# A graph network on one core: the building turn reordered, evictions by three banks, stores by nine squares

## The edit

In building, ScalarE takes the square root ahead of the second half of the evictions and copies the first-layer sum `acc0` to `hT` in the same turn, behind the row sums. Squares are evicted by nine sets a block (eight of three banks, one of one), the sets alternate between the two bank groups from block to block, and `acc0` lies in columns 375 to 499 of a bank whose first 375 hold a square. The similarity rows are stored in units of nine squares out of four slots, ahead of the attribute load of the turn. The load of `x` for the first layer (`x0`) goes to the ring's last buffer as soon as the attributes are used up, the first three pieces are loaded before all rows have landed, TensorE reads `over_n` ahead of its last first-layer sum, and the second part of the edges is loaded and prepared later.

```diff
-SETS = 10
-FIVES = 5
-SLOTS_S = 7
+SETS = 9
+UNIT = 9
+UNITS = 3
+SLOTS_S = 4
 RING = 4
-EARLY = 2
+EARLY = 3
...
-        ring = at(P_RING, [RING, 3200])
+        ring = at(P_RING, [RING, 3200])[:, ::-1, :]
+        x0 = at(P_RING, [NB, D], F32, B)
...
-        st_s = [at(A_STS + n * GB * B, [GB, B]) for n in range(SLOTS_S)]
+        st_s = [at(A_STS + n * UNIT * B, [UNIT, B]) for n in range(SLOTS_S)]
...
-        acc0 = bank_sets[1][:, 2, 0:B]
+        acc0 = bank_sets[1][:, 2, 3 * B:4 * B]
...
             for i in range(FIRST, LAST):
+                b = i - 3
+                if 0 <= b < NB:
+                    for k in range(UNITS):
+                        sp.wait_ge(S["set_out"], 2 * (SETS * b + 3 * k + 3))
+                        u, lo, hi = b * UNITS + k, k * UNIT, min(NB, k * UNIT + UNIT)
+                        sp.dma_start(dense_b[SIM][b][:, lo * B:hi * B], st_s[u % SLOTS_S][:, 0:hi - lo, :].rearrange("p s n -> p (s n)"))\
+                            .then_inc(sim_out[u % SLOTS_S], 16)
+                    for m in range(2):
+                        sp.dma_start(dense_b[m][b], st_c[b % 2][:, m, :, :].rearrange("p s n -> p (s n)")).then_inc(row_out[b % 2], 16)
                 n = i + 4
...
-                if n == 1:
+                if n == 2:
+                    edges(0)
+                if n == 3:
                     sp.dma_start(xa[0:B, :, :], x.rearrange("(b p) d -> p b d", p=B)).then_inc(S["ld_x"], 16)
...
+                if n == 4:
+                    edges(1)
+                    edges(2)
+                if n == 5:
+                    edges(3)
+                if n == NC:
                     sp.wait_ge(S["dots_done"], 2 * NC)
...
+                    sp.dma_start(x0[:, :, :], x.rearrange("(b p) d -> p b d", p=B)).then_inc(S["ld_x0"], 16)
+                if n == NC + 3:
+                    sp.wait_ge(S["routed"], NC)
+                    load(0, 0, 0)
             for k in range(SLOTS_S):
-                sp.wait_ge(sim_out[k], 16 * len(range(k, NB * FIVES, SLOTS_S)))
+                sp.wait_ge(sim_out[k], 16 * len(range(k, NB * UNITS, SLOTS_S)))
+            load(0, 0, 1)
+            load(0, 0, 2)
             for k in range(2):
                 sp.wait_ge(row_out[k], 32 * len(range(k, NB, 2)))
             sp.sem_inc(S["built"], 1)
-            sp.wait_ge(S["l0_done"], NB)
-            sp.dma_start(xb[0:B, :, :], x.rearrange("(b p) d -> p b d", p=B)).then_inc(S["ld_x0"], 16)
-            for k in range(EARLY):
-                load(0, 0, k)
...
             def evict(b, sets):
                 if sets[0] == 0 and b >= 2:
                     act.wait_ge(row_out[b % 2], 32 * (b // 2))
-                    act.wait_ge(S["l0_done"], b - 1)
                 for k in sets:
-                    u, part = b * FIVES + k // 2, slice(3 * (k % 2), 3 + 2 * (k % 2))
+                    u, lo, hi = b * UNITS + k // 3, 3 * k, min(NB, 3 * k + 3)
...
             for i in range(FIRST, LAST):
-                if 0 <= i - 3 < NB:
-                    evict(i - 3, range(5, SETS))
                 n = i + 1
                 if 0 <= n < NC:
...
                     nc.scalar.activation(normr[:, n % 2, 0:JS[n]], norm2[:, n % 2, 0:JS[n]], ACT.Sqrt).then_inc(S["norm_out"], 1)
+                if 0 <= i - 3 < NB:
+                    evict(i - 3, range(5, SETS))
...
-                    if b >= 2:
-                        act.wait_ge(S["l0_done"], b - 1)
-                        nc.scalar.copy(hT[:, (b - 2) * B:(b - 1) * B], acc0).then_inc(S["h_out"], 1)
...
+                b = i - 3
+                if 0 <= b < NB:
+                    act.wait_ge(S["l0_done"], b + 1)
+                    nc.scalar.copy(hT[:, b * B:(b + 1) * B], acc0).then_inc(S["h_out"], 1)
                 if 0 <= i - 2 < NB:
                     evict(i - 2, range(0, 5))
...
                         if bank == 0 and turn >= 2:
                             pe.wait_ge(S["set_out"], 2 * (turn - 1))
-                        to = bank_sets[half][:, bank, :]
+                        if bank == 2 and s < 6 and turn % 2 and b:
+                            pe.wait_ge(S["h_out"], b)
+                        to = bank_sets[turn % 2][:, bank, :]
...
+                if i - 3 == NB - 1:
+                    pe.wait_ge(S["nov_ready"], 1)
+                    over_n = pe.value_load(nov_i[0:1, 0:1], min_val=0, max_val=E)
                 if 0 <= i - 3 < NB:
                     first_layer(i - 3)
...
-            pe.wait_ge(S["set_out"], 2 * SETS * NB)
-            pe.wait_ge(S["nov_ready"], 1)
-            over_n = pe.value_load(nov_i[0:1, 0:1], min_val=0, max_val=E)
+            pe.wait_ge(S["h_out"], NB)
...
                 if i == 0:
                     memory_gru()
-                    edge_part(1)
...
+                if i == 2:
                     dve.wait_ge(S["xs_mid"], 1)
                     v.tensor_tensor(xs_a[:, 2, :, :], x_t, xs_a[:, 1, :, :], ALU.subtract).then_inc(S["x_split"], 1)
+                    edge_part(1)
...
-                relu_add(0, g, xb)
+                relu_add(0, g, x0)
```

More of the change, by code:

```diff
@@ L124, in at @@
             return a
-        A_ATTR, A_STS, A_RHS, A_L, A_OH, A_LE, A_FOUND = 0, 4352, 8727, 11821, 12909, 14235, 14405
+        A_ATTR, A_STS, A_RHS, A_L, A_OH, A_LE, A_FOUND = 0, 4352, 8852, 11946, 13034, 14235, 14405
         A_OHK, A_STC, A_XS = 14848, 25600, 31850
         P_RING, P_XS0, P_XS1, P_XB, P_XT, P_CT, P_WORK, P_OBUF = 0, 12800, 17600, 22400, 25600, 28725, 31850, 35664
-        ring = at(P_RING, [RING, 3200])
+        ring = at(P_RING, [RING, 3200])[:, ::-1, :]
         xa = sb("xa", [128, NB, D])
@@ L202, in program @@
         frow = sb("frow", [B, F])
[L203 to L206, removed]
+        fkey, fdo, fso, fdb, fsbl, fdg, fsk, ft2, ft9, ftmp = (at(A_OHK + n * T, [T], F32, B) for n in range(10))
+        kb, same, same_tri = (at(A_OHK + 10 * T + n * B, [B], F32, B) for n in range(3))
+        ohoff = at(A_OHK + 10 * T + 3 * B, [B], BF16, B)
+        rhs12 = at(A_OHK + 10 * T + 4 * B, [NB, F], BF16, B)
         counts = sb("counts", [B, NB, FN])
@@ L307, in load, with edges @@
                     .then_inc(piece_in[turn % RING], 16)
+            def edges(k):
+                a = (dst, src, ty2, ty9)[k]
+                for c, w in PARTS[1]:
+                    sp.dma_start(ei[:, k, AT[c]:AT[c + w]].rearrange("p (c j) -> p c j", j=JS[c]), edge_dram(a, c, w)).then_inc(S["ld_edges2"], 16)
             for i in range(FIRST, LAST):
+                b = i - 3
[7 more added lines that the diff above has]
+                        sp.dma_start(dense_b[m][b], st_c[b % 2][:, m, :, :].rearrange("p s n -> p (s n)")).then_inc(row_out[b % 2], 16)
                 n = i + 4
@@ L315, in _ @@
                         sp.dma_start(attr_buf[n % 2][lo:hi, 0:JS[n], :], attr_dram(n)[lo:hi]).then_inc(attr_in[n % 2], 16)
-                if n == 1:
+                if n == 2:
+                    edges(0)
+                if n == 3:
                     sp.dma_start(xa[0:B, :, :], x.rearrange("(b p) d -> p b d", p=B)).then_inc(S["ld_x"], 16)
[L318 to L322, removed]
-                    sp.wait_ge(S["dots_done"], 2 * NC)
[L324 to L335, removed]
+                if n == 4:
[4 more added lines that the diff above has]
+                if n == NC:
+                    sp.wait_ge(S["dots_done"], 2 * NC)
+                    sp.dma_start(x0[:, :, :], x.rearrange("(b p) d -> p b d", p=B)).then_inc(S["ld_x0"], 16)
+                if n == NC + 3:
+                    sp.wait_ge(S["routed"], NC)
+                    load(0, 0, 0)
             for k in range(SLOTS_S):
-                sp.wait_ge(sim_out[k], 16 * len(range(k, NB * FIVES, SLOTS_S)))
+                sp.wait_ge(sim_out[k], 16 * len(range(k, NB * UNITS, SLOTS_S)))
+            load(0, 0, 1)
+            load(0, 0, 2)
             for k in range(2):
@@ L377, in _ @@
                             sp.wait_ge(S["piece_used"], turn - RING + 1)
+                        if turn == RING - 1:
+                            sp.wait_ge(S["lin_free"], G)
                         if turn >= EARLY:
@@ L463, in evict @@
                     act.wait_ge(row_out[b % 2], 32 * (b // 2))
-                    act.wait_ge(S["l0_done"], b - 1)
                 for k in sets:
-                    u, part = b * FIVES + k // 2, slice(3 * (k % 2), 3 + 2 * (k % 2))
-                    lo, hi = GB * (k // 2) + part.start, GB * (k // 2) + part.stop
-                    if k % 2 == 0 and u >= SLOTS_S:
+                    u, lo, hi = b * UNITS + k // 3, 3 * k, min(NB, 3 * k + 3)
+                    if k % 3 == 0 and u >= SLOTS_S:
                         act.wait_ge(sim_out[u % SLOTS_S], 16 * (u // SLOTS_S))
-                    ps = bank_sets[k % 2]
+                    ps, first = bank_sets[(b * SETS + k) % 2], lo - (k // 3) * UNIT
                     act.wait_ge(S["set_done"], b * SETS + k + 1)
@@ L473, in evict @@
```

(31 more changed lines are left out.)

## The program it belongs to

```python
x = _layernorm(x + relu((x + segment_sum(x[src], dst)) @ new_w.T + lin_b))       # new_w from a GRU step
x = _layernorm(x + relu(segment_sum(where(ty2 == 0, x[src] @ Wd.T + bd, x[src] @ Wc.T + bc), dst) + x @ Ws.T + bs))
edge_sim = l2norm(edge_attr, axis=1) @ l2norm(question_emb[0])
# two rounds of  z = 0.5 * z + 0.5 * segment_sum(z[src] * edge_sim, dst) / deg,  from z = x
x = _layernorm(x + z)
x = _layernorm(x + gru_cell(segment_sum(x[src] @ W_msg.T + b_msg + embed[ty9], dst), x))
```

## Where the time went without the edit

| What | Before |
|---|---|
| median of 3 runs | 1513.33 us (1512.21 to 1515.44) |
| the profiled execution's own time | 1510.26 us |
| its span in the trace | 1508.4 us |
| busy share of TensorE / VectorE / ScalarE / GpSimd | 79% / 52% / 39% / 11% |
| granted clock of TensorE, mean | 0.914 |
| L784, matmuls of the five passes, share of the chain of waits | 38% |

### Its profile

One profiled execution on the slowest core, in us unless ns is written; L12 is line 12 of the kernel. 1 busy time (PEld: TensorE's weight loads), 2 busy tenths in 40 slices (PEclk: granted clock), 3 DMA queues, 4 the chain that ended last, 5 costly groups with the idle time before them and its releaser, 6 DMA issues.

```text
span 1508.4 us, 24480 instructions
## 1 busy us (share of the span) xinstructions
PE 1186.7 (79%) x9944; PEld 890.7 (59%) x9944; DVE 788.1 (52%) x951; ACT 595.4 (39%) x2308; POOL 161.5 (11%) x163
## 2 busy tenths in 40 slices
PE   0014878878787867777747999999999999999994
PEld 0012666666665656565636666777666666666772
DVE  5288998989988898999336000211100023322333
ACT  2345777777777777865501100000000000013223
POOL 1011312213131313132000000000000000000000
PEclk9956988798898998899968999999999999999997
DMA  5313365464646454543453466457788888753430
GB/s 123 71 43 86 129 196 190 152 233 133 241 143 212 160 184 160 197 188 130 181 160 87 149 192 193 150 170 253 257 288 279 289 296 277 263 175 117 129 112 17
DMA packets 138170, 264.24 MB, mean 175 GB/s; under 512 B 19792, under 2 KB 78330, under 8 KB 135028
## 3 DMA queue, kind: packets, MB, share of 16 engines
q1 hardware_dynamic: 133694, 252.87, 50.9%
q10 hardware_dynamic: 4334, 9.39, 2.2%
HBM read 180.63 MB, written 81.60 MB: 174 GB/s over the span
## 4 chain that ended last, share of the span: by engine, by line
PE 61%; ACT 14%; DMA 9%; DVE 5%; issue 1%; SPq 1%; POOL 1%; ACTq 0%; DVEq 0%
PE banks L784 38%; DMA sim_sum<-arena 8%; PE banks L683 6%; PE banks L663 4%; ACT arena L472 4%; ACT arena L509 4%; PE gx L641 4%; ACT arena L474 2%; ACT arena L567 1%; PE banks L798 1%; DMA arena<-in_x 1%; PE banks L666 1%; PE banks L665 1%; ACT countsT L498 1%; PE banks L839 1%
## 5 line engine op out<-in xcount | busy, mean ns | idle before, releaser
L784 PE MATMUL banks<-arena 125*128 125x375 bf16 (+3 forms) x2750 | 443.2, 320 | 14.4 <-ACT arena L567 14.2
L784 PEld LDWEIGHTS banks<-arena 125*128 125x128 bf16 (+1 forms) x2750 | 309.5, 113 | 143.7 <-ACT arena L567 20.4
L663 PE MATMUL banks<-arena 128*128 128x375 bf16 x650 | 229.6, 367 | 87.2 <-ACT arena L474 78.8
L472 ACT CAST arena<-banks 128x750 bf16<-128x750 f32 x250 | 172.4, 689 | 91.6 <-PE banks L666 68.0
L567 ACT COPY arena<-banks 128x375 f32<-128x375 f32 (+1 forms) x50 | 18.5, 423 | 385.6 <-PE banks L784 385.6
L665 PE MATMUL banks<-arena 128*128 128x125 bf16 x650 | 158.5, 244 | 0.0
L666 PE MATMUL banks<-arena 128*128 128x125 bf16 x650 | 158.4, 244 | 0.0
L641 PE MATMUL gx<-arena 125*128 125x364 bf16 x425 | 75.5, 331 | 94.0 <-DVE arena L1003 94.0
L457 ACT ACTIVATE countsT<-arena 125x128 bf16<-125x128 f32 x425 | 124.6, 305 | 43.3 <-DMA arena<-in_edge_attr 43.3
L1035 DVE TENSOR_TENSOR arena<-iota,countsT 128x4992 bf16<-128x4992 bf16 (+2 forms) x50 | 138.0, 2761 | 6.2 <-PE cnt L670 6.2
L1037 DVE TENSOR_TENSOR arena<-arena,countsT 128x4992 bf16<-128x4992 bf16 (+2 forms) x50 | 137.9, 2758 | 1.7
(11 more groups left out here) (209 smaller groups left out, 1541.1 us busy)
## 6 DMA issues: line engine op xcount, KB each, us to landing
arena<-sim_sum SPq DMA_DIRECT2D x50, 1562.5 KB, 6.6
sim_sum<-arena SPq DMA_DIRECT2D x125, 312.5 KB, 7.9
arena<-count_all SPq DMA_DIRECT2D x50, 781.2 KB, 4.5
arena<-in_edge_attr SPq DMA_DIRECT2D x24, 952.0 KB
count_all<-arena SPq DMA_DIRECT2D x25, 781.2 KB, 10.0
count_ctrl<-arena SPq DMA_DIRECT2D x25, 781.2 KB, 11.5
arena<-count_ctrl SPq DMA_DIRECT2D x25, 781.2 KB, 4.4
countsT<-in_L_gnn_wt_w ACTq DMA_DIRECT2D x16, 512.0 KB, 4.4
```

Source lines behind the costliest of these rows:

```text
L472: nc.scalar.copy(st_c[b % 2][:, :, lo:hi, :], ps[:, 0:hi - lo, B:3 * B].rearrange("p c (m n) -> p m c n", n=B)).then_inc(S["set_out"], 1)
L663: nc.tensor.matmul(to[:, 0:3 * B].rearrange("p (k n) -> p k n", n=B), hot[:, SRC, i, :], hot[:, HI:CTL + 1, i, 0:B], start=first, stop=Fal ...
L784: last = nc.tensor.matmul(acc[h][:, 0:HALF[h]].rearrange("p (b n) -> p b n", n=B), lhs, piece[:, lo:hi, r, :], start=(s == 0 and p3 == 0), ...
```

## Forecast, written ahead of the run

The prediction took VectorE to set the pace in building, its idle time bounding the gain there at 42.6 us. Sum: 1513.3 - 38 - 3 - 17 = 1455 us, 8 times in 10 between 1436 and 1482 us.

## Measured

The kernel now needs 5.4% less time.

The kernel after takes 1431.84 us (median of 4 runs, 1430.05 to 1432.99), the kernel before beside it 1512.77 us: a ratio of 0.9464, 95% interval 0.9444 to 0.9484, or 81 us less. The profiled execution took 1431.69 us with a span of 1429.5 us. The forecast was 1455 us, with 1436 to 1482 us as its range.

A forecast was written before the change was run, and what follows sets the result against it.

The forecast's parts named there:

- the start: Stretch before the first one-hot tile: no term for it in the sum; only remarked that the first pieces are loaded sooner.
- the largest term: Building turns: of VectorE's at most 42.6 us of idle time, 38 us were taken as saved.
- The turns: Building of the dense matrices: VectorE sets the pace, waiting 2.0 us each in 21 turns for ScalarE's square root; 38 us.
- The end of building: Between building and aggregating 17 us off; in the last blocks, once VectorE has finished, 3 us off.
- reading a register: Ahead of L740, between building and aggregating: TensorE loses 5.7 us reading a register, now read earlier; 4 us should be kept.
- the wait for `x`: Between building and aggregating: VectorE's 12.9 us wait for the load, now issued about two blocks earlier, goes.
- fewer evictions: Last blocks of building: ten evictions a block become nine, which counts only there; 3 us, an estimate.
- The passes: Aggregation after building: taken as unchanged, 0 us.
- The feared other side: Building turns: late stores or the sum's copy keep VectorE's wait, 25 turns grow 1.5 us each, 1534 us; slower 0.04.

## Review

### Why the prediction was wrong

The direction was right, the size was not: 58 us were forecast and 81 came. The sum put the start at nothing, and that alone is as large as the whole shortfall; the reason given for the largest term was wrong too.

**The main cause.** Two reorderings carry most of the 81 us. ScalarE no longer stops ahead of the row sums to copy the first-layer sum: with that copy moved alone, the kernel before went from 1510.6 to 1474.4 us. And SyncE no longer issues the loads of `x` and of the second part of the edges ahead of the third attribute load: with those loads put back early, the kernel after took 1453.3 instead of 1431.8 us.

**The start, put at nothing (23.7 us): the step that failed.** The sum began at 130 us, where the waits it used begin, and gave no reason for leaving out what lies before, though ScalarE stood 43.3 us there for attributes and VectorE 34.2 us in one piece behind it. The diff moved the loads of `x` and of the second edges, and the forecast did not price that. SyncE issued them in the order of the program: eight edge loads behind the load of `x` held it for 40 us in the kernel before, and the third attribute load came behind them. With the loads put back early, 21.1 of the 23.7 us were lost again; the other 2.6 us stay open. The Trainium skill, page "Perfetto Trace Analysis", section 'What "DMA-bound" means', gives as one way to be bound by DMA that the issuing engine's track is solid with DMA slices. The trace agrees for the stretch from 8.94 to 49.35 us.

**The turns (41.9 us, forecast 38): right size, wrong cause.** The forecast said that VectorE sets the pace and that the square root on ScalarE, standing behind the second half of the evictions, costs it 2.0 us a turn. Moving the root alone gave 1509.9 against 1510.6 us, no difference that can be told from noise. The pace was set by a loop without VectorE: row sums, stores issued behind them, an eviction waiting for a slot, the squares, the first-layer sum, its copy, and the row sums again, some 25.9 us a turn against 23.7 us in the kernel after, where VectorE's own work fills the turn. The 42.6 us that VectorE waited for the root were its slack against that loop; they told how much could be won before VectorE became the limit, and that is why the size came out. They did not tell what to move. The forecast had listed the copy and the slots as things that make the root late, but valued the parts through the root. Alone, the copy took off 36 us and the stores 19 us; together with the rest the turns lost 41.9 us, since behind both stands VectorE, now busy 98.39 of 100 us. With the copy put back in the kernel after, 16 us were lost; with the root put back, 7 us, of which 3.9 us are one longer wait of VectorE in the last, shorter turn. The stores put back behind the attribute load in the kernel after, and the sets of three banks alone, were not tried. The Trainium skill, page "Perfetto Trace Analysis", section "Optimization Strategy", advises to take the gaps of the most-contended engine and look for what writes the semaphore that ends them. Taken one step, that leads here to the root, and the measurement decides against it: the gap's last writer was not its cause.

**The end of building (10.0 us, forecast 17 and 3).** That VectorE would no longer wait for `x` was right. Two things were off. The 5.7 us ahead of the matmul that closes `cnt`, the sums kept in PSUM over all turns, were put down to reading a register, of which 4 us should go; the read was moved ahead, and the gap stayed, as the timeline of TensorE shows, in before and in after:

```profile
756.02 0.33 PE L685 MATMUL banks<-ident_bf,arena 125*128 125x125 bf16 x3
761.88 0.43 PE L740 MATMUL cnt<-zrow 125*128 125x300 bf16 x1 [5.53 <-issue]
```

```profile
687.81 0.33 PE L691 MATMUL banks<-ident_bf,arena 125*128 125x125 bf16 x3
694.96 0.43 PE L746 MATMUL cnt<-zrow 125*128 125x300 bf16 x1 [6.82 <-issue]
```

It even grew, by 1.3 us; what makes it was not tried. And VectorE, freed of the wait for `x`, met the linear map behind that matmul 4.0 us too early. So from that matmul to VectorE's first work on the layer 8.9 us were saved (14.9 to 6.0), not 12.9. The last blocks gave 2.6 us: from the last one-hot tile to the end of the last first-layer sum 20.1 us instead of 22.7, near the 3 us given for fewer evictions, though no run changed the evictions alone.

**The passes (3.3 us, forecast 0).** 3.0 us of this come behind their last matmul, where the mean granted clock of TensorE was 0.70 of full speed in the kernel before and 0.78 after, a mixture of its two levels, 1.2 and 2.4 GHz. With the copy put back in the kernel after it was 0.70 again, and that stretch 36.7 us instead of 33.5, though its program is the same. That the change caused these 3 us is not shown.

**The feared other side came once.** The forecast named larger stores that land later, in four slots, or the moved copy holding up the evictions, as the way to a slower kernel. The copy waited 13.2 us in 4 turns, 12.4 us of it where building ends. A store of nine squares lands in 2.8 us at the median, where one of five took 7.9 us; since five squares took 2.2 us with the stores put ahead alone, that is the place of the stores and not their size. But the one wait for a store that is left is long, 11.7 us, and the moved load of `x` stands right ahead of that store (SyncE's timeline and the chain of waits, in after):

```profile
609.59 0.30 SPq L343 DMA_DIRECT2D arena<-in_x  x1
609.93 13.45 SPq L322 DMA_DIRECT2D sim_sum<-arena  x1
```

```profile
609.93 17.94 DMA sim_sum<-arena
```

The store behind the load took 17.94 us from its issue to its landing. ScalarE's eviction waited for it, the root stood behind that eviction, and VectorE's one wait for the root that is left, 5.1 us, follows. So, by this chain, the load of `x`, moved ahead, ended a wait of 12.9 us and brought VectorE one of 5.1 us. Another place for it was not tried.

### What to carry to other kernels

Idle time of the busiest engine measures at most how much can be won, not what to move: follow the chain of waits through one whole turn, and where it comes back to its first line without touching that engine, what has to be cut is a link of that loop. Change one link alone before trusting the reason; here the link that ended the visible wait was by itself worth nothing, and a copy that waited for another engine ahead of independent work was worth 36 us. Read the start as closely as the steady state: an engine that issues loads in order serves the urgent one only behind all that was put before it. The same holds for a load that is moved: see what then stands behind it.

### What the runs showed of the hardware

The time that SyncE takes to issue a transfer depended on what stood ahead of it. The same two loads of `dst` (174.3 and 3.9 KB) held SyncE for 26.17 us right behind the load of `x` (1562.5 KB), and 25.95 us when that order was put back, but 8.29 us when they were issued behind attribute loads alone. A load of `x` itself took SyncE 0.37 us to issue, and 0.30 us late in building.

That it is the load of `x`, and not only the small runs of the edge loads, is borne out by the store that stands right behind its second load in the kernel after: no edge load is near, and yet that store took 17.94 us from issue to landing, where the median of such stores is 2.8 us; and it took 13.45 us to issue, where the median is 0.34 us. How the 26 us share out between the two was not taken apart.
